# Routing of a token batch in 18 slots instead of 29, Pool's routing work ahead of its products, and the table of full blocks made during the first blocks

## The chip, the core and the metric

The kernel runs on one core of a Trainium2 chip. The core has five engines that each run their own instruction list in order: TensorE (PE in the profile, its weight loads PEld), VectorE (DVE), ScalarE (ACT), GpSimd (POOL) and SyncE (SP, which here only issues DMAs). Engines wait for each other on semaphores. The metric is device time in microseconds (us), lower is better.

## The reference

The input is 32 images of 16x16 pixels with 64 channels, which makes 8192 tokens. The block does two things.

```python
x = x + conv_attention(layernorm(x))      # 8 heads of 32, windows of 8x8 pixels, plus a 3x3 convolution of v, then w_out
t = layernorm(tokens(x))
logits = t @ Wg + bg                      # 8 experts
top_w, top_i = top_k(logits, 2); top_w = softmax(top_w)
out = x + sum over the two chosen experts e of top_w[e] * (gelu(t @ W1[e] + b1[e]) @ W2[e] + b2[e])   # hidden size 256
```

Which experts a token uses is known only after its logits, so the kernel sorts tokens by their pair of experts (28 pairs).

## The kernel before

**Attention.** The 8192 tokens are 64 tiles of 128, and 4 tiles make a group (16 groups, two images each). The program is written in slots: slot 4g+u belongs to tile u of group g. In one slot the stages of several tiles stand side by side: PE makes the scores of tile t (L1335), DVE takes maximum and difference (L1016, L1019), ACT the exponential (L744), DVE in the next slot the row sums and their reciprocals `rs` (L1024, L1027), Pool the normalised products `pn` (L604), PE two slots later transposes them (L1418) and a slot after that multiplies with the values (L1429). In slot u=3 of the next group PE adds the projection to the group's convolution (L1397), ACT copies the sum out as `ys` (L777), and in slot u=2 of the group after that DVE adds the residual (L1046, L1048) and takes statistics (L1051).

**Routing.** Each engine's routing work is interleaved in these slots. A batch b is two groups (in the kernel before, the last two batches are one group each). Its step s stands in slot `stats_slot(b) + PLANS[b][s]`, that is, so many slots after the batch's last statistics. The steps of a batch, in order: norm (Pool, L551 to L574), halves (ACT L659, L661; from batch 5 on partly DVE L986), low (Pool L579, later DVE L993), turned (PE transposes, L1286), xs (ACT, L671), gate (PE, L1298), gate_out (ACT, L678), logits, top, index, classes (DVE, L909 to L954), tanh (ACT), ranks (PE, L1315 and L1317), ranks_out (ACT, L692), weights and place (DVE, L962 to L977), and send (Pool, L590). place gives each token its row number; one send per tile is an indirect DMA that scatters the tile's 128 rows to `rows_hbm`, so there are 64 sends. place of a batch adds to a running count, so batches go in order.

**Blocks.** When all 64 sends have landed, SP reads blocks of 128 rows back, and 91 blocks run one after the other: 28 blocks with one per expert pair, then 63 possible full blocks whose experts are read from a table `tbu`. Per block PE does L1456, L1467, L1477, L1481, ACT the gelu (L817), DVE the weighting (`combine`), Pool an indirect DMA to the output (L626). Before the first block DVE computes the table, PE transposes it (L1450), DVE copies it to `tbu`.

Within a slot the order on an engine is the order of the code. On Pool, before the change:

```python
                        ins.then_inc(pn_ready, 1)
                        if real(nn):
                            normalise(nn, u)
                    for b, k in due("norm", g, u):
                        token_norm(b, k)
```

Of the kernel before, what the change touches and what calls it, by code (L numbers as in the profile page):

```python
# [20 lines left out]
P = 128  # L21
WT = WSZ * WSZ
NT = B * HI * WI // P
TG = 4
# [75 lines left out]
WINDOWS = 3  # L100


def stats_slot(b):
# [5 lines left out]
STEADY = dict(norm=(1, 2, 3), halves=(5, 6, 7, 8), low=(6, 8), turned=13, xs=14, gate=17, gate_out=18, logits=20, top=(21, 21),  # L109
              index=(21, 22), classes=(22, 23), tanh=24, weights=25, ranks=25, ranks_out=26, place=29,  # L110
              send=(29, 30, 31, 32, 33, 34, 35, 36))
PLANS = {b: STEADY for b in range(2)}
PLANS[2] = dict(STEADY, send=(29, 30, 30, 31, 31, 32, 32, 33))
PLANS[3] = dict(STEADY, classes=(22, 22), tanh=23, weights=24, ranks=23, ranks_out=23, place=24, send=(25, 25, 26, 26, 27, 27, 28, 28))
PLANS[4] = dict(norm=(1, 2, 3), halves=(5, 6, 7, 8), low=(6, 8), turned=13, xs=14, gate=15, gate_out=15, logits=16, top=(16, 16),
                index=(17, 17), classes=(18, 18), tanh=19, weights=19, ranks=19, ranks_out=19, place=20, send=(20, 20, 21, 21, 22, 22, 23, 23))
PLANS[5] = dict(norm=(1, 1, 1), halves=(2, 3, 4, 5), low=(4, 6), turned=8, xs=8, gate=9, gate_out=9, logits=10, top=(10, 11),
                index=(11, 11), classes=(12, 12), tanh=13, weights=13, ranks=13, ranks_out=14, place=14, send=(15, 15, 15, 16, 16, 16, 17, 17))
PLANS[6] = dict(norm=(1, 1, 1), halves=(2, 2, 3, 3), low=(3, 4), turned=5, xs=5, gate=6, gate_out=6, logits=6, top=(6, 6),
                index=(7, 7), classes=(7, 7), tanh=8, weights=8, ranks=8, ranks_out=9, place=9, send=(10, 10, 11, 11, 12, 12, 13, 13))  # L120
PLANS[7] = dict(norm=(1, 1, 1), halves=(2, 2), low=(3,), turned=4, xs=4, gate=5, gate_out=5, logits=5, top=(5,),
                index=(5,), classes=(6, 6), tanh=6, weights=6, ranks=7, ranks_out=7, place=7, send=(9, 9, 9, 9))
PLANS[8] = dict(norm=(1, 1, 1), halves=(2, 2), low=(2,), turned=3, xs=3, gate=3, gate_out=3, logits=3, top=(4,),
                index=(4,), classes=(4, 4), tanh=4, weights=4, ranks=5, ranks_out=5, place=5, send=(6, 6, 6, 6))
# [24 lines left out]
def program(nc, x, w_q, w_k, w_v, w_local, b_local, w_out, b_out, wg, bg, w1, b2, w2b1, cst, cst16, rows_hbm, out):  # L149
    ctx = ExitStack()  # L150
    with ctx:
# [322 lines left out]
        def _(pool):  # L474
# [119 lines left out]
            def body(g):  # L594
                nn = sh(g, 2)
                for u in range(TG):
                    t, v = tile(g, u)
# [13 lines left out]
                    for b, k in due("norm", g, u):  # L611
                        token_norm(b, k)
                    for b, k in due("low", g, u):
                        if b < LATE:
                            low_half(groups(b)[k])
                    for b, k in due("send", g, u):
                        send(b, k)
# [15 lines left out]
        def _(act):  # L633
# [82 lines left out]
            def body(g):  # L716
                nxt = sh(g, 1)
                for u in range(TG):
                    if real(nxt):
                        if u == 1:  # L720
# [3 lines left out]
                            if is_step(nxt, 0):  # L724
# [4 lines left out]
                                           src.rearrange("p (m y c) -> p m y c", m=IG, y=HI)).then_inc(xsp_ready, 1)  # L729
                        if u in (2, 3):  # L730
# [59 lines left out]
                    for b, k in due("xs", g, u):  # L790
                        second_xs(b)
                    for b, k in due("gate_out", g, u):
                        gate_out(b)
# [4 lines left out]
                    for b, k in due("ranks_out", g, u):  # L798
                        ranks_out(b)
# [21 lines left out]
        def _(dve):  # L821
# [328 lines left out]
            dve.wait_ge(tb_done, 1)  # L1150
            nc.vector.tensor_copy(tbu[:], turn[X16][0:3, 0:DYN + 1]).then_inc(table_ready, 1)
            dve.wait_ge(table_ready, 1)
# [30 lines left out]
            for j in range(BLOCKS):  # L1183
                combine(j)
                while taken < 2 * DYN and taken * BLOCKS < (j + 3) * 2 * DYN:
                    take_weights(taken // 2, taken % 2)
                    taken += 1

        @block.tensor
        def _(pe):  # L1190
# [75 lines left out]
            def window_read(g):  # L1266

                for b in range(LATE):
# [4 lines left out]
                    if b < WINDOWS and 4 * g - 1 <= stats_slot(b) + PLANS[b]["ranks"] <= 4 * g + 2:  # L1273
                        wait(pe, rank_ready, b + 1)
# [27 lines left out]
            def ranks(b, g):  # L1302
# [4 lines left out]
                if b < WINDOWS:  # L1307
                    wait(pe, x1_ready, at(sh(g, -2), 2, 2))
                else:
                    wait(pe, a_ready, PAIRS * NG)  # L1310
# [9 lines left out]
            def body(g):  # L1320
                nxt, prv, prv2 = sh(g, 1), sh(g, -1), sh(g, -2)
                for u in range(TG):
# [25 lines left out]
                    if u == 1:  # L1348
                        if real(prv):
# [8 lines left out]
                            last.then_inc(conv_done, 1)  # L1358
                        if real(nxt):
# [6 lines left out]
                    if u == 2:  # L1366
                        if real(nxt):
# [4 lines left out]
                            do_a(nxt, 0)  # L1372
                            do_a(nxt, 1)
# [70 lines left out]
                    for b, k in due("ranks", g, u):  # L1444
                        ranks(b, g)
            steps(body, -1, LAST)

            pe.wait_ge(tb_ready, 1)
# [38 lines left out]
            for j in range(BLOCKS + 1):  # L1487
# [4 lines left out]
                if j > 0:  # L1492
                    ffn2(j - 1)
# [37 lines left out]
```

## Time and profile before

| what | value |
|---|---|
| time, median of 3 runs | 539.33 us (538.46 to 540.79) |
| the profiled execution's own time | 541.26 us |
| its span, first to last instruction | 539.5 us |
| PE busy | 448.4 us, 83% |
| DVE busy | 386.5 us, 72% |
| ACT busy | 348.4 us, 65% |
| POOL busy | 312.3 us, 58% |
| mean granted TensorE clock | 0.915 of full speed |

Shares of the span mix stages with different limits: attention to about 329 us, a stretch without blocks to 386 us, and the blocks. The granted clock has two levels, 1.00 (2.4 GHz) and 0.50 (1.2 GHz).

### The profile page before, as it was taken

How to read it: one execution, taken by the hardware profiler on the slowest of the kernel's cores; microseconds unless marked ns; L12 is line 12 of the kernel's file. 1: busy time of each engine (PE TensorE's matmuls, PEld its weight loads, DVE VectorE, ACT ScalarE, POOL GpSimd, SP SyncE). 2: the span in 40 equal slices, each digit the busy share in tenths (PEclk: the TensorE clock that was granted, in tenths of full speed). 3: DMA queues.
4: the chain of work that ended last, by engine and by line, in shares of the span. 5: the costliest groups of instructions: out<-in, count | busy, mean ns of one | idle time of the engine just before them, and what ended most of it. 6: DMA issues, size and time to landing. Idle time of an engine off the chain costs nothing.

```text
span 539.5 us, 12901 instructions
## 1 busy us (share of the span) xinstructions
PE 448.4 (83%) x4081; PEld 337.6 (63%) x4081; DVE 386.5 (72%) x1283; ACT 348.4 (65%) x940; POOL 312.3 (58%) x484
## 2 busy tenths in 40 slices
PE   5999999899999999999969765100399999999981
PEld 5475656566666666575646542100399999999981
DVE  4889888786668869979759946636057777778760
ACT  3566676696786876966757442210359998988970
POOL 4044344746546365687674587777236667676661
PEclk9999999999999999999979986555569999999996
DMA  8709000000000000000000001111212223232300
GB/s 245 163 18 238 2 1 1 2 2 1 1 2 2 1 1 2 16 12 19 14 16 12 26 21 47 40 36 51 75 39 67 56 62 79 67 78 66 79 15 1
DMA packets 36170, 22.60 MB, mean 42 GB/s; under 512 B 13536, under 2 KB 33755, under 8 KB 36104
## 3 DMA queue, kind: packets, MB, share of 16 engines
q1 hardware_dynamic: 30312, 14.77, 11.7%
q0 software_dynamic: 4960, 6.72, 3.8%
q8 instruction: 34, 0.56, 0.4%
q10 hardware_dynamic: 832, 0.28, 0.2%
q14 instruction: 32, 0.26, 0.2%
HBM read 12.94 MB, written 9.27 MB: 41 GB/s over the span
## 4 chain that ended last, share of the span: by engine, by line
PE 51%; issue 14%; DVE 13%; POOL 12%; ACT 5%; DMA 2%; SPq 1%; POOLq 0%; ACTq 0%
PE bank L1481 16%; PE bank L1467 8%; POOL rows_hbm L590 7%; PE bank L1335 6%; PE bank L1429 5%; PE bank L1397 3%; PE bank L1418 3%; PE bank L1262 3%; DVE mx L1016 3%; PE bank L1356 2%; POOL pn L604 2%; DVE sm L1024 2%; DVE sc L1019 1%; DVE bd L1038 1%; PE bank L1456 1%
## 5 line engine op out<-in xcount | busy, mean ns | idle before, releaser
L604 POOL TENSOR_TENSOR pn<-pe_,rs 128x256 f32<-128x256 f32 x128 | 78.0, 629 | 133.4 <-DVE rs L1027 125.8
L626 POOL DMA_INDIRECT out<-zs x91 | 89.7, 986 | 58.3 <-issue 30.8
L590 POOL DMA_INDIRECT rows_hbm<-rowb,posu x64 | 64.4, 1007 | 18.8 <-issue 17.7
L744 ACT ACTIVATE pe_<-sc 128x512 f32<-128x512 f32 x64 | 40.6, 634 | 47.9 <-DVE sc L1019 47.8
L1335 PE MATMUL bank<-bd,aa 128*64 128x128 f32 x1024 | 70.9, 281 | 0.5 <-ACT aa L737 0.5
L1429 PE MATMUL bank<-pt,bt 128*128 128x256 f32 x256 | 67.8, 389 | 3.5 <-ACT zs L757 3.5
L1335 PEld LDWEIGHTS bank<-bd,aa 128*64 128x64 f32 x1024 | 55.4, 138 | 19.2 <-issue 12.8
L1016 DVE TENSOR_REDUCE mx<-bank 128x8 f32<-128x512 f32 x64 | 43.7, 683 | 25.3 <-PE bank L1335 24.7
L1176 DVE SCALAR_TENSOR_TENSOR zs<-bank,zs 128x64 f32<-128x64 f32 x91 | 25.7, 282 | 41.1 <-PE bank L1481 39.3
L1429 PEld LDWEIGHTS bank<-pt,bt 128*128 128x128 f32 x256 | 44.8, 195 | 7.2 <-ACT pt L752 3.7
L1019 DVE TENSOR_TENSOR sc<-bank,mx 128x512 f32<-128x512 f32 x64 | 44.3, 692 | 2.2
L737 ACT ACTIVATE aa<-bank 128x512 f32<-128x512 f32 x64 | 35.1, 600 | 14.8 <-PE bank L1262 14.8
L1418 PE MATMUL bank<-ident,pn 128*128 128x128 f32 x256 | 40.3, 281 | 3.6 <-POOL pn L604 3.3
L1024 DVE TENSOR_REDUCE sm<-pe_ 128x8 f32<-128x512 f32 x64 | 43.2, 675 | 0.0
L752 ACT COPY pt<-bank 128x512 f32<-128x512 f32 x64 | 36.9, 576 | 8.4 <-PE bank L1418 8.4
L817 ACT ACTIVATE aa<-bank,rowb 128x128 f32<-128x128 f32 x120 | 37.9, 375 | 6.4 <-PE bank L1467 2.3
L659 ACT ACTIVATE rowb<-rowb,nm,rstd 128x64 f16<-128x64 f32 x64 | 27.0, 447 | 22.8 <-POOL nm L574 22.8
L757 ACT COPY zs<-bank 128x512 f32<-128x512 f32 x64 | 37.9, 592 | 5.3 <-PE bank L1429 5.0
L817 ACT ACTIVATE aa<-bank,wrec 128x128 f32<-128x128 f32 x112 | 35.6, 377 | 8.2 <-PE bank L1467 5.2
L1418 PEld LDWEIGHTS bank<-ident,pn 128*128 128x128 f32 x256 | 29.0, 143 | 17.3 <-issue 10.5
L1356 PE MATMUL bank<-xsp,cv 128*128 128x512 f16 x144 | 37.0, 402 | 0.0
L806 ACT COPY zs<-bank 128x128 f16<-128x128 f16 x91 | 24.2, 266 | 17.0 <-PE bank L1456 17.0
(245 smaller groups left out, 1062.2 us busy)
## 6 DMA issues: line engine op xcount, KB each, us to landing
zs<-rows_hbm SPq DMA_DIRECT2D x91, 66.0 KB
wloc<-in_L_conv_w_local SPq DMA_DIRECT2D x2, 1152.0 KB, 9.0
rows_hbm<-zrow SPq DMA_DIRECT2D x1, 1914.0 KB, 14.5
x_sb<-in_x SPq DMA_DIRECT2D x3, 512.0 KB, 9.6
out<-zs POOLq DMA_INDIRECT x91
wloc<-in_L_ffn_W SPq DMA_DIRECT2D x2, 512.0 KB, 6.1
rows_hbm<-rowb,posu POOLq DMA_INDIRECT x64, 2.3
wrec<-in_w2b SPq DMA_DIRECT2D x1, 520.0 KB, 4.3
```

The costliest lines, as they stand in the source:

```text
L590: nc.gpsimd.indirect_dma_start(out=rows_hbm, out_offset=bass.IndirectOffsetOnAxis(ap=posu[:, t:t + 1], axis=0), in_=rowb[:, t], in_offset= ...
L604: ins = nc.gpsimd.tensor_tensor(pn[:, v % 2, :].rearrange("p (a y k c) -> p a k y c", a=PAIRS, k=2, c=WSZ)[:, :, k], pe_[:, v % 2].rearran ...
L626: nc.gpsimd.indirect_dma_start(out=out, out_offset=bass.IndirectOffsetOnAxis(ap=idx_j, axis=0), in_=ob[:, j % LANES], in_offset=None, boun ...
L817: nc.scalar.activation(hh[:, j % 2, q], hidb[j % 2][x][:, k * P:(k + 1) * P], ACT.Gelu, scale=1.0 / (XS * WS), bias=weights_of(j)[:, x, R_ ...
L1016: nc.vector.tensor_reduce(mx[:, v % 2], src, axis=AX.X, op=ALU.max).then_inc(mx_ready, 1)
L1019: nc.vector.tensor_tensor(sc[:, v % 2], src, mx[:, v % 2].unsqueeze(2).broadcast_to([P, HEADS, WT]), ALU.subtract).then_inc(sub_ready, 1)
L1024: nc.vector.reduce_sum(sm[:, v % 2], pe_[:, v % 2], axis=AX.X).then_inc(sum_ready, 1)
L1335: last = nc.tensor.matmul(dots[v % 2][w * WT:(w + 1) * WT, pr * P:(pr + 1) * P], aa[:, b, pr, w * TG * WT + v * WT:w * TG * WT + (v + 1) * ...
L1356: last = nc.tensor.matmul(attb[:], cv[:, k].rearrange("p a c -> p (a c)"), rhs, start=(k == 0), stop=False, skip_group_check=True)
L1418: last = nc.tensor.transpose(ptb[:, pr * P:(pr + 1) * P], pn[:, v % 2, pr * P:(pr + 1) * P], ident[:])
L1429: last = nc.tensor.matmul(zo[:, :, :, w, :], bt[:, t % 2, 2 * v + w], pt[:, v % 2, :, w * WT:(w + 1) * WT], start=True, stop=True)
L1481: last = nc.tensor.matmul(o[:, x * C:(x + 1) * C], hh[:, j % 2, q], weights_of(j)[:, x, R_W2 + k * C:R_W2 + (k + 1) * C], start=False, sto ...
```

## The change

1. All batches are two groups, so there are 8 instead of 9. The table of slots is new: a steady batch's place stands 17 slots after its statistics and its sends in slots 18 to 25, in place of 29 and 29 to 36. Batch 5's eight sends are all in slot 72, batch 6's in 76, batch 7's in 78.
2. On Pool, norm, low and send of a slot stand ahead of the slot's products, no longer behind them. On ACT, xs and gate_out of batches 0 to 4 stand first in their slot, and ranks_out of batches 0 to 3 behind the copy `xsp`. On PE, ranks of batches 0 to 3 stand in slot u=1 behind the convolution, and write another part of the bank.
3. The transposition of the table stands behind the second block's step on PE, and DVE's copy to `tbu` behind the first `combine`.

```diff
-BATCH = [(2 * b, 2) for b in range(NG // 2 - 1)] + [(NG - 2, 1), (NG - 1, 1)]
+BATCH = [(2 * b, 2) for b in range(NG // 2)]
...
-STEADY = dict(norm=(1, 2, 3), halves=(5, 6, 7, 8), low=(6, 8), turned=13, xs=14, gate=17, gate_out=18, logits=20, top=(21, 21),
-              index=(21, 22), classes=(22, 23), tanh=24, weights=25, ranks=25, ranks_out=26, place=29,
+STEADY = dict(norm=(1, 2, 3), halves=(4, 5, 6, 7), low=(6, 8), turned=9, xs=10, gate=10, gate_out=11, logits=11, top=(12, 12),
+              index=(13, 13), classes=(13, 14), tanh=15, ranks=15, ranks_out=15, weights=16, place=17,
...
 def rank_words(b):
-            n = TG * BATCH[b][1] + 1
-            return turn[XT][:, P:P + n * CLS] if b < WINDOWS else turn[X16][:, 0:n * CLS]
+            return turn[X16][:, 2 * P:2 * P + (TG * BATCH[b][1] + 1) * CLS]
...
                 for u in range(TG):
+                    for b, k in due("norm", g, u):
+                        token_norm(b, k)
+                    for b, k in due("low", g, u):
+                        if b < LATE:
+                            low_half(groups(b)[k])
+                    for b, k in due("send", g, u):
+                        send(b, k)
                     t, v = tile(g, u)
...
+                    for b, k in due("xs", g, u):
+                        if b <= 4:
+                            second_xs(b)
+                    for b, k in due("gate_out", g, u):
+                        if b <= 4:
+                            gate_out(b)
                     if real(nxt):
...
                             last.then_inc(conv_done, 1)
+                        for b, k in due("ranks", g, u):
+                            if b < 4:
+                                ranks(b, g)
                         if real(nxt):
...
                             do_a(nxt, 0)
+                            for b, k in due("ranks", g, 1):
+                                wait(pe, rank_ready, b + 1)
                             do_a(nxt, 1)
...
                 combine(j)
+                if j == 0:
+                    dve.wait_ge(tb_done, 1)
+                    nc.vector.tensor_copy(tbu[:], outb[1][0:3, 4 * P - DYN - 1:4 * P]).then_inc(table_ready, 1)
+                    dve.wait_ge(table_ready, 1)
...
                 if j > 0:
                     ffn2(j - 1)
+                if j == 1:
+                    pe.wait_ge(tb_ready, 1)
+                    nc.tensor.transpose(outb[1][0:3, 4 * P - DYN - 1:4 * P], tb[0:DYN + 1, 0:3], ident[0:DYN + 1, 0:DYN + 1]).then_inc(tb_done, 1)
```

Three places show how the instructions move. The names are the program's: `pn` the products, `vp`, `rstd` and `nm` the norm, `rows_hbm` the target of the sends; line numbers of the changed kernel differ from those of before.

Pool behind the last tile's product, before: norm of batch 6, sends, norms of the two single groups, sends.

```order
L604 TENSOR_TENSOR pn<-pe_,rs 128x32x8 x2
L551 TENSOR_TENSOR vp<-st 128x8
...
L574 TENSOR_TENSOR nm<-vp,rstd 128x8
L590 DMA rows_hbm<-rowb,posu 237568x132 x11
L551 TENSOR_TENSOR vp<-st 128x4
...
L590 DMA rows_hbm<-rowb,posu 237568x132 x12
...
L590 DMA rows_hbm<-rowb,posu 237568x132 x18
L626 DMA out<-zs 8192x64 x91
```

The same place in the changed kernel:

```order
L606 TENSOR_TENSOR pn<-pe_,rs 128x32x8 x2
L546 TENSOR_TENSOR vp<-st 128x8
...
L569 TENSOR_TENSOR nm<-vp,rstd 128x8
L585 DMA rows_hbm<-rowb,posu 237568x132 x4
L546 TENSOR_TENSOR vp<-st 128x8
...
L569 TENSOR_TENSOR nm<-vp,rstd 128x8
L585 DMA rows_hbm<-rowb,posu 237568x132 x24
L621 DMA out<-zs 8192x64 x91
```

Of the 64 sends, 41 stood behind the last product, and 28 do now; one norm of the last batch takes the place of two.

Pool around slots 55 to 57, where batch 5's norm stands, before: the whole norm is in one piece behind a product.

```order
L604 TENSOR_TENSOR pn<-pe_,rs 128x32x8 x2
L529 TENSOR_TENSOR hl<-xn,hl 128x4x64
L551 TENSOR_TENSOR vp<-st 128x8
...
L574 TENSOR_TENSOR nm<-vp,rstd 128x8
L590 DMA rows_hbm<-rowb,posu 237568x132
L604 TENSOR_TENSOR pn<-pe_,rs 128x32x8 x2
```

The same place in the changed kernel:

```order
L606 TENSOR_TENSOR pn<-pe_,rs 128x32x8 x2
L524 TENSOR_TENSOR hl<-xn,hl 128x4x64
L546 TENSOR_TENSOR vp<-st 128x8
...
L561 TENSOR_TENSOR vp<-vp 128x8
L585 DMA rows_hbm<-rowb,posu 237568x132
L606 TENSOR_TENSOR pn<-pe_,rs 128x32x8 x2
L564 TENSOR_SCALAR vp<-vp 128x8
...
L569 TENSOR_TENSOR nm<-vp,rstd 128x8
L585 DMA rows_hbm<-rowb,posu 237568x132
L606 TENSOR_TENSOR pn<-pe_,rs 128x32x8 x2
```

A product now stands between the norm's parts, and the halves that need its result stand in slots 58 and 59, where they stood in 56 to 59.

PE around a steady batch's ranks (`oh,seq` makes the ranks, `bd,aa` the scores), before: behind the last slot of a group.

```order
L1429 MATMUL bank<-pt,bt 128x32x8 x2
L1298 MATMUL bank<-wg_hl,xs 128x16 x8
L1315 MATMUL bank<-oh,seq 128x252
L1317 MATMUL bank<-oh,seq 128x224
...
L1317 MATMUL bank<-oh,seq 128x28
L1335 MATMUL bank<-bd,aa 64x128 x8
```

The same batch's ranks in the changed kernel:

```order
L1337 MATMUL bank<-bd,aa 64x128 x8
L1358 MATMUL bank<-xsp,cv 128x512 x9
L1317 MATMUL bank<-oh,seq 128x252
L1319 MATMUL bank<-oh,seq 128x224
...
L1319 MATMUL bank<-oh,seq 128x28
L1368 MATMUL bank<-ident,hl 128x128 x4
L1425 MATMUL bank<-ident,pn 128x128 x4
```

The ranks now stand behind the convolution and ahead of the four transposes that start the next group's input.

## Rows read from the trace of the kernel before

**Rows 1.** The chain that ended last: start us, us, what.

```profile
381.22 2.41 DMA rows_hbm<-rowb,posu
384.89 1.86 DMA zs<-rows_hbm
```

**Rows 2.** Pool in order of time: start us, us, operation [idle before <-releaser].

```profile
304.38 1.44 POOL L604 TENSOR_TENSOR pn<-pe_,rs 128x256 f32<-128x256 f32 x2
...
313.86 1.43 POOL L604 TENSOR_TENSOR pn<-pe_,rs 128x256 f32<-128x256 f32 x2
315.26 0.20 POOL L551 TENSOR_TENSOR vp<-st 128x8 f32<-128x8 f32 x1
...
320.56 1.08 POOL L590 DMA_INDIRECT rows_hbm<-rowb,posu  x1 [0.55 <-issue]
...
349.71 1.17 POOL L590 DMA_INDIRECT rows_hbm<-rowb,posu  x1 [0.30 <-issue]
...
381.22 0.97 POOL L590 DMA_INDIRECT rows_hbm<-rowb,posu  x1 [0.30 <-issue]
```

**Rows 3.** PE in order of time, same columns.

```profile
278.87 0.61 PE L1438 MATMUL bank<-xsp,both 128*128 128x512 f16 x1 [4.09 <-ACT xsp L728]
...
304.17 1.09 PE L1335 MATMUL bank<-bd,aa 128*64 128x128 f32 x16
...
322.57 2.04 PE L1429 MATMUL bank<-pt,bt 128*128 128x256 f32 x4 [3.49 <-ACT zs L757]
325.29 3.57 PE L1397 MATMUL bank<-zs,wvo 128*64 128x512 f32 x8 [0.67 <-ACT zs L757]
332.23 1.03 PE L1286 MATMUL bank<-ident,rowb 128*128 128x128 f16 x8 [3.37 <-DVE rowb L993]
...
347.74 0.42 PE L1315 MATMUL bank<-oh,seq 128*128 128x252 f16 x1
...
386.19 0.29 PE L1456 MATMUL bank<-ident,zs 128*128 128x128 f16 x1 [11.36 <-DMA zs<-rows_hbm]
```

**Rows 4.** Stretches: length, busy us (instructions) of PE, PEld, DVE, ACT, POOL, clock, DMA.

```profile
124.28:141.44 17.16, 17.16 (x141) 11.16 (x140) 12.06 (x26) 10.89 (x21) 12.08 (x28) 1.00 0.00 1
158.70:175.87 17.17, 17.17 (x144) 11.16 (x141) 13.87 (x44) 10.98 (x22) 11.50 (x27) 1.00 0.01 2
175.87:193.91 18.04, 17.70 (x151) 11.50 (x149) 14.88 (x47) 16.57 (x40) 7.64 (x13) 1.00 0.01 1
230.10:247.27 17.17, 17.17 (x144) 11.16 (x141) 14.19 (x30) 10.36 (x22) 14.24 (x29) 1.00 0.04 14
247.27:267.28 20.01, 18.10 (x151) 11.38 (x149) 17.93 (x67) 16.68 (x40) 13.51 (x20) 1.00 0.06 18
267.28:291.22 23.94, 19.85 (x143) 12.71 (x141) 16.39 (x45) 12.98 (x28) 15.83 (x31) 0.86 0.04 13
386.19:400.30 14.11, 13.78 (x94) 13.33 (x94) 4.71 (x16) 8.67 (x30) 2.91 (x3) 0.50 0.28 68
```

**Rows 5.** ACT in order of time, columns as in rows 2.

```profile
277.31 0.77 ACT L659 ACTIVATE rowb<-rowb,nm,rstd 128x64 f16<-128x64 f32 x2 [4.95 <-POOL nm L574]
...
334.79 0.27 ACT L678 COPY gx<-bank 128x128 f32<-128x128 f32 x1 [0.36 <-PE bank L1298]
```

**Rows 6.** DVE in order of time, columns as in rows 2.

```profile
305.38 0.48 DVE L974 TENSOR_TENSOR cnt<-cnt,rk 128x28 f32<-128x28 f32 x1
...
341.71 0.22 DVE L909 SCALAR_TENSOR_TENSOR lg<-gx,bg_sb 128x64 f32<-128x64 f32 x1
...
342.78 0.97 DVE L986 TENSOR_SCALAR xn<-rowb,rstd,nm 128x64 f32<-128x64 f32 x4
...
346.55 0.39 DVE L954 TENSOR_TENSOR oh<-cid,cst_sb 128x224 f16<-128x224 f32 x1
...
350.07 0.19 DVE L974 TENSOR_TENSOR cnt<-cnt,rk 128x28 f32<-128x28 f32 x1
...
351.01 0.17 DVE L977 CAST posu<-pos 128x8 uint32<-128x8 f32 x1
```

More of the change, by code:

```diff
@@ L112 @@
[L112 to L124, printed above, removed]
+STEADY = dict(norm=(1, 2, 3), halves=(4, 5, 6, 7), low=(6, 8), turned=9, xs=10, gate=10, gate_out=11, logits=11, top=(12, 12),
+              index=(13, 13), classes=(13, 14), tanh=15, ranks=15, ranks_out=15, weights=16, place=17,
+              send=(18, 19, 20, 21, 22, 23, 24, 25))
@@ new lines @@
+PLANS = {b: STEADY for b in range(3)}
+PLANS[3] = dict(STEADY, send=(18, 19, 20, 20, 21, 21, 22, 22))
+PLANS[4] = dict(STEADY, top=(12, 12), index=(12, 12), classes=(13, 13), tanh=14, ranks=14, ranks_out=14, weights=15, place=15,
+                send=(16, 16, 17, 17, 18, 18, 18, 18))
+PLANS[5] = dict(norm=(2, 2, 3), halves=(4, 4, 5, 5), low=(5, 6), turned=7, xs=7, gate=8, gate_out=8, logits=9, top=(10, 10),
+                index=(10, 10), classes=(10, 10), tanh=12, ranks=12, ranks_out=12, weights=13, place=13, send=(18,) * 8)
@@ L127, in parts @@
+PLANS[6] = dict(norm=(2, 2, 2), halves=(6, 6, 7, 7), low=(7, 8), turned=9, xs=9, gate=10, gate_out=10, logits=10, top=(11, 11),
+                index=(11, 11), classes=(11, 11), tanh=12, ranks=12, ranks_out=12, weights=13, place=13, send=(14,) * 8)
+PLANS[7] = dict(norm=(1, 1, 1), halves=(2, 2, 3, 3), low=(3, 4), turned=4, xs=5, gate=5, gate_out=5, logits=5, top=(6, 6),
+                index=(6, 6), classes=(6, 6), tanh=7, ranks=7, ranks_out=7, weights=7, place=7, send=(8,) * 8)
 def parts(b, step, g, u):
@@ L610, in body @@
                             normalise(nn, u)
[L611 to L617, printed above, removed]
             steps(body, 0, LAST)
@@ L729, in body @@
                                            src.rearrange("p (m y c) -> p m y c", m=IG, y=HI)).then_inc(xsp_ready, 1)
+                            for b_, k in due("ranks_out", g, u):
+                                ranks_out(b_)
                         if u in (2, 3):
@@ L790, in body @@
                     for b, k in due("xs", g, u):
-                        second_xs(b)
+                        if b > 4:
+                            second_xs(b)
                     for b, k in due("gate_out", g, u):
-                        gate_out(b)
+                        if b > 4:
+                            gate_out(b)
                     for b, k in due("halves", g, u):
@@ L1306, in ranks @@
                 wait(pe, rank_ready, b)
[L1307 to L1310, printed above, removed]
+                wait(pe, a_ready, min(at(sh(g, 1), PAIRS, 0), PAIRS * NG))
                 if b == 0:
@@ L1444, in body @@
                     for b, k in due("ranks", g, u):
-                        ranks(b, g)
+                        if b > 3:
+                            ranks(b, g)
             steps(body, -1, LAST)
-            pe.wait_ge(tb_ready, 1)
             pe.wait_ge(rank_ready, NB)
-            nc.tensor.transpose(turn[X16][0:3, 0:DYN + 1], tb[0:DYN + 1, 0:3], ident[0:DYN + 1, 0:DYN + 1]).then_inc(tb_done, 1)
             def rows_t(j):
```

10 lines of the change are left out of this document (2 added, 8 removed).

## Prediction

> **What bounds the kernel now.** I read the chain of waits first, from its end. The blocks cannot start before the last send has landed: that send leads to the read of the first block [rows 1], and PE, idle for 11.36 us, starts its first block product at 386.19 [rows 3]. Next, Pool's timeline before that point: the last tile's product ends at 315.29, batch 6's norm and its issue gap take until 320.56, and from there to 381.22 Pool only issues sends and two more norms, one send every 1.27 us or so (0.97 and a gap of 0.30) [rows 2]. So from the last score product at 304.17 [rows 3] to the first block at 386.19 there are 82.0 us, and Pool's 41 sends fill most of them. Routing steps of DVE, ACT and PE lie beside them. The blocks, 386.19 to 539.5, are 153.3 us that the change leaves alone.
>
> Before 304.17 the attention groups set the pace. The stretches in rows 4 are cut where a group's first score product starts (groups 6, 8, 9, 12, 13, 14): 17.2 us where PE is busy throughout, 18.0 and 20.0 where DVE is busy for 14.9 and 17.9 us of them, and 23.9 in group 14. There all engines stand: ACT waits 4.95 us for batch 5's norm on Pool [rows 5], PE 4.09 us behind it [rows 3], and the granted clock falls to a mean of 0.86 [rows 4].
>
> **Attention after the change.** *Start.* Batch 0's eight transposes (1.03 us at half clock [rows 3], half that at full) move from group 6 to group 5, so group 6 starts at about 124.8 instead of 124.28.
>
> *Groups 6 to 13.* DVE's routing per batch stays the same, but the slots spread it: in group 13 of before, place, top, index and classes meet in neighbouring slots; now logits, top, index and the first half of classes fall into the even group, the second half, weights and place into the odd one. DVE has 12.06 us per group without routing and 12.06 + 2.13 and + 5.87 with it (groups 6, 12, 13 [rows 4]), so evened out it has 12.06 + 4.0 = 16.1 in each. That lies between group 9 (14.88, which took 18.04) and group 13 (17.93, which took 20.01), but PE's own work is 17.17 to 17.70 [rows 4] and ACT's halves and xs are spread too. I take 17.75 per group, 35.5 per pair; the bounds are 34.9 (PE alone) and 37.2 (groups 12 and 13 as they are). Four pairs: 142.0, to 266.8.
>
> *Sends ahead of products.* On Pool the sequence is cyclic: product, normalise, norm, low, send, next product. Moving the loop's first half ahead of the product shifts each step by one slot and changes no neighbour, so by itself it costs nothing. Its cover is Pool's wait for `rs`: Pool is busy 14.24 of 17.17 us in group 12, where sends and a norm already meet [rows 4]. With that cover gone, each send would cost 1.3 us.
>
> *Groups 14 and 15.* Batch 5's norm ends one product later, but its halves follow two slots later than before, so the stop of group 14 goes, and with it the half clock. DVE still has batch 4's top, index and classes and batch 5's halves there: like group 13, I take 20.0 (bounds 17.4 and 23.9). Three more tiles take 12.0 (before 304.17 - 291.22 = 12.95). Last score product at 298.8, 5.4 earlier.
>
> *ranks, xs, gate_out.* The same instructions at other places. ranks now waits for classes of the slot before, in front of the transposes for the next group. PE reaches it behind a whole slot and the next one's scores and convolution; DVE's half of classes has that time. The trace has no such wait; its bounds are 0 and the 4.09 us of PE's longest one in attention [rows 3]. I take 0, as DVE only has to be no later than PE's next scores, which wait for DVE anyway; the other end is a rival.
>
> **The drain after the change.** Every step from the last score product on:
>
> 1. Last product on Pool ends 10.5 later (before 315.29 - 304.17 = 11.1): 309.3.
> 2. Batch 6's norm and the gap, 320.56 - 315.26 = 5.3, then 4 sends of 1.28: Pool is free at 319.7.
> 3. The last group's statistics. In before, the projection ends at 328.86, 13.6 after the last product, with 3.49 and 0.67 of PE waits for `zs` copies, which stood behind halves waiting for the norm [rows 3]; those halves now stand two slots behind the last copy, so 9.4 are left. ys, transposes, two sums and statistics follow, five pieces that I estimate at 0.5 each (like pieces take 0.27 to 1.03 in rows 3, 5 and 6); at full clock the projection is half its 3.57, so 10.2 to 11.9. I take 11: 320.3, hardly later than Pool is free.
> 4. The last norm, 5.3 with its gap: first of batch 5's sends at 325.6, batch 6's turn at 325.6 + 8 x 1.28 = 335.8.
> 5. Is batch 6's place done by then? One batch's chain, from before: transposes to gate_out 332.23 to 335.06, 2.8; logits to classes 341.71 to 346.94 less a foreign 0.97, 4.3; ranks to place 347.74 to 351.18, 3.4 [rows 3, 5, 6]; 10.5 in sum, 11 with the low half. Between its parts DVE does the last batch's halves (2 x 0.97) and low halves, after waiting for the norm (325.1), and PE its transposes: place at about 336.4. Batch 7 follows by 8: 344.4, before its sends' turn at 336.5 + 10.2 = 346.7.
> 6. So 16 sends from 336.5; the last starts at 355.7. From the last send to the first block product it was 386.19 - 381.22 = 4.97: 360.7.
>
> **Blocks.** 153.3 as before. The table's transposition and copy leave a stretch where PE idled (11.36 us) and stand beside the first blocks; the second block's output waits for them. At most one handover, about 0.5 us, hidden by PE's half-clock start (386.19 to 400.30 at 0.50 [rows 4]); I take 0. That start returns, since PE stays nearly idle in the drain.
>
> **Sum.** 360.7 + 153.3 = 514.0 span; own time lies 541.26 - 539.5 = 1.8 above it: 515.8, 25.5 below 541.26. The median of before is 539.33, 1.9 under its profiled execution: 513.8, rounded to **514**. Of the gain 5.4 come from attention and 20.1 from the drain.
>
> **A page against it.** DVE's sum L974 took 0.48 us beside a Pool product (304.38 to 305.82) and 0.19 beside a send (349.71 to 350.88) [rows 2, 6]: products hold it up, sends do not. The Trainium skill, page "SBUF — State Buffer", section "SBUF: two separate sides", says that DVE and GpSimd share one pair of ports as an exclusive lock, held for a whole instruction, when DVE has two SBUF inputs and the GpSimd operation reads SBUF; by that rule, the trace agrees for products. Were sends to lock as well, moving them among the tiles would be paid on DVE; that is a rival below.
>
> **Rivals.**
>
> - *The old pace stays.* Groups with sends keep the pace of groups 12 and 13: 37.2 per pair, because it was Pool and ACT and not DVE's lumps. For it: in group 13 ACT is busy 16.68 us, and norm's parts, 5.3 us in one piece, now stand one product earlier beside two or three sends. Against: group 12, with sends and a norm, took 17.17. Four pairs cost 6.8 more: 520.6. Chance 0.20.
> - *Faster.* PE sets every group (34.9 per pair, 2.4 less), group 14 takes 17.4 (2.6 less), and the drain stays at full clock for longer (1.7 less): 507. Chance 0.12.
> - *Sends hold DVE.* The 13 sends that move in front of the last product (36 for 23) and the 23 that move earlier cost attention up to 1.28 each on DVE: 13 x 1.28 = 16.6 more, 530.4. Against: the 0.19 above. Chance 0.04.
> - *The chain and not Pool.* Batch 6 and 7's steps, with each handover late, set the end: 5 more, 519. This is a case inside the forecast's range.
> - *Slower: ranks stops PE.* In front of the next group's transposes, a wait for classes stops XT, `bd` and so the next scores, as in group 14, where 4.09 us of PE wait and the half clock behind it made 23.94 of 17.17, 6.8 lost. Once per batch, for batches 0 to 3: 27.2 more, 541.0, which is +0.3%; above 7.1 per batch (28.4 in all) it is slower by more than 0.5%. For it: the wait is now in mid-slot. Against: DVE's classes end near PE's arrival, so a wait of 1 us, not 4. Chance 0.04.
> - *No gain.* Sends land early but something else holds the first block at 386: the chain shows nothing else there. Chance 0.02.
>
> **Numbers.** Forecast 514, own range 508 to 519, chance 0.58. With the faster case and the old pace it is 0.90; the range 505 to 526 cuts a little from both ends and holds 0.82. A measurement here can tell about 0.5% (2.7 us) from no change; faster by more than that: the forecast, its neighbours and the lock case, 0.93; within: 0.04; slower: 0.03.
>
> **What would show it.** Sends stand evenly among products from group 8 on, about 36 of 64 before the last product; group 14 near 20 us with the clock at 1.00; groups 6 to 13 at 17.2 to 18.3. The last norm starts within 1 us of the last statistics. The 16 last sends run without a gap, after one of about 1 us ahead of batch 6's; PE's first block at about 361. Wrong, if PE shows waits over 1 us ahead of the ranks products, if DVE's small operations lengthen beside sends, if Pool waits long for a place in the drain, or if the first two blocks wait for the table.

## The result and the profile after

The changed kernel takes 520.87 us (median of 10 executions, 517.21 to 530.14), the kernel before 540.44 us (median of 10 beside it): ratio 0.9647, 95% interval 0.9604 to 0.969. The forecast was 514 with a range of 505 to 526; its own, narrower range, 508 to 519, was missed. Of the cases it priced, "the old pace stays" (520.6) comes nearest.

The changed kernel was profiled twice, and the two executions agree in attention and drain but not in how long the first blocks run at half clock. The rows are from the second (own time 520.45, span 518.65), which lies at the median. Ratios are taken from fast executions alone and medians from all, so the two need not agree to the last per cent.

The chain that ended last still leads over the last send and the read of the first block (start, us, what), 22 us earlier than in [rows 1]:

```profile
358.96 2.28 DMA rows_hbm<-rowb,posu
362.50 1.94 DMA zs<-rows_hbm
```

Pool in order of time (start, us, operation, idle before and its releaser), to be read against [rows 2]:

```profile
311.82 1.22 POOL L606 TENSOR_TENSOR pn<-pe_,rs 128x256 f32<-128x256 f32 x2
313.01 0.20 POOL L546 TENSOR_TENSOR vp<-st 128x8 f32<-128x8 f32 x1
...
318.30 1.11 POOL L585 DMA_INDIRECT rows_hbm<-rowb,posu  x1 [0.32 <-issue]
...
323.24 0.29 POOL L546 TENSOR_TENSOR vp<-st 128x8 f32<-128x8 f32 x1
...
328.63 1.14 POOL L585 DMA_INDIRECT rows_hbm<-rowb,posu  x1 [0.62 <-issue]
...
339.82 0.97 POOL L585 DMA_INDIRECT rows_hbm<-rowb,posu  x1 [0.80 <-DVE posu L983]
...
358.96 0.97 POOL L585 DMA_INDIRECT rows_hbm<-rowb,posu  x1 [0.30 <-issue]
```

Batch 6's norm starts at 313.01, behind the last product; four sends of batch 4 follow, then the last norm (323.24), and from 328.63 on 24 sends with one gap above the usual 0.30, of 0.80 ahead of batch 6's first. So 28 sends stand behind the last product, and 36 ahead of it.

PE in order of time, first in groups 8 and 9, then from the last score product on, same columns, against [rows 3]:

```profile
171.76 0.66 PE L1425 MATMUL bank<-ident,pn 128*128 128x128 f32 x4 [0.79 <-POOL pn L606]
...
185.48 0.28 PE L1317 MATMUL bank<-oh,seq 128*128 128x252 f16 x1 [0.98 <-DVE oh L960]
...
303.00 1.09 PE L1337 MATMUL bank<-bd,aa 128*64 128x128 f32 x16
...
323.52 1.04 PE L1291 MATMUL bank<-ident,rowb 128*128 128x128 f16 x8 [2.92 <-DVE rowb L999]
...
343.33 0.39 PE L1317 MATMUL bank<-oh,seq 128*128 128x252 f16 x1 [4.74 <-DVE oh L960]
...
363.88 0.26 PE L1462 MATMUL bank<-ident,zs 128*128 128x128 f16 x1 [19.32 <-DMA zs<-rows_hbm]
```

Two waits are new in attention: PE stands 0.98 us ahead of ranks (1.22, 0.98, 1.55 and 1.54 in groups 7, 9, 11 and 13), and 0.79 us for Pool's product in the first slot of group 8 (0.46 and 0.45 in groups 10 and 12, 1.64 in 14). PE reaches the first block 19.32 us after its last work, and 22.3 us earlier than before.

Stretches: length, then busy us (instructions) of PE, PEld, DVE, ACT and POOL, clock, DMA; groups 6, 8, 9, 11 and 14, all of groups 6 to the last score product, and the first blocks at half clock, against [rows 4]:

```profile
124.59:141.50 16.91, 16.91 (x143) 10.98 (x141) 13.71 (x46) 12.48 (x26) 9.48 (x23) 1.00 0.00 1
160.62:178.54 17.92, 17.13 (x143) 10.96 (x141) 15.05 (x51) 12.48 (x26) 13.52 (x28) 1.00 0.04 12
178.54:197.41 18.87, 17.89 (x150) 11.62 (x149) 17.77 (x47) 14.98 (x35) 13.71 (x20) 1.00 0.05 16
215.00:234.45 19.45, 17.90 (x151) 11.62 (x150) 18.31 (x53) 14.98 (x35) 14.28 (x21) 1.00 0.05 15
271.47:290.24 18.77, 17.13 (x143) 10.96 (x142) 15.77 (x60) 12.43 (x26) 14.15 (x28) 1.00 0.05 17
...
363.88:380.80 16.92, 16.56 (x110) 15.88 (x111) 5.64 (x21) 9.63 (x34) 4.05 (x4) 0.50 0.24 60
```

```profile
124.59:303.00 178.41, 168.72 (x1411) 109.93 (x1409) 158.51 (x477) 129.83 (x283) 124.41 (x215) 1.00 0.04 14
```

Group 14 fell from 23.94 to 18.77 and keeps full clock. The groups before it did not become 17.75 each: an even one with sends takes 17.6 to 17.9, an odd one 18.9 to 19.5, and each has 0.5 to 1.6 us in which PE is not busy, which are the two waits above. Groups 6 to 13 took 143.0 us before (124.28 to 267.28 in [rows 4]) and take 146.9 now (124.59 to 271.47), so there the change loses 3.9 us; that attention ends sooner at all is due to group 14.

In the other profiled execution the same stretch of first blocks stayed at 1.2 GHz for 33.7 us:

```profile
363.56:397.30 33.74, 33.42 (x220) 32.73 (x221) 11.64 (x41) 17.74 (x65) 9.90 (x10) 0.50 0.18 48
```

Its span is 526.3 us with the first block at 363.56, the other's 518.65 with it at 363.88: all of the 7.7 us between them lies in the blocks (162.7 against 154.8).

### The profile page after: what moved, and what is told of

It is laid out like the page before. It is cut to its first block, busy times and chain, and to the rows that moved or that the text cites. A ratio compares the mean times of both kernels' runs of the same rounds, so it can differ in the third digit from the quotient of the medians.

```text
span 526.3 us, 12853 instructions
## 1 busy us (share of the span) xinstructions
PE 451.3 (86%) x4080; PEld 342.9 (65%) x4080; DVE 389.6 (74%) x1262; ACT 349.1 (66%) x936; POOL 312.2 (59%) x471
## 4 chain that ended last, share of the span: by engine, by line
PE 53%; DVE 20%; POOL 11%; issue 11%; ACT 2%; DMA 2%; SPq 1%; POOLq 0%; ACTq 0%; DVEq 0%
PE bank L1487 17%; PE bank L1473 9%; PE bank L1337 5%; PE bank L1436 5%; POOL rows_hbm L585 5%; DVE mx L1022 3%; PE bank L1425 3%; DVE sm L1030 3%; PE bank L1269 3%; PE bank L1358 3%; PE bank L1404 3%; POOL pn L606 2%; DVE bd L1044 2%; DVE topi L930 1%; PE bank L1462 1%
## 5 line engine op out<-in xcount | busy, mean ns | idle before, releaser
L585 POOL DMA_INDIRECT rows_hbm<-rowb,posu x64 | 65.0, 1016 | 20.1 <-issue 18.0
L1436 PE MATMUL bank<-pt,bt 128*128 128x256 f32 x256 | 65.9, 380 | 0.3 <-ACT zs L760 0.3
L1436 PEld LDWEIGHTS bank<-pt,bt 128*128 128x128 f32 x256 | 43.6, 190 | 3.8 <-issue 0.5
L740 ACT ACTIVATE aa<-bank 128x512 f32<-128x512 f32 x64 | 34.9, 596 | 13.6 <-PE bank L1269 13.6
L1425 PEld LDWEIGHTS bank<-ident,pn 128*128 128x128 f32 x256 | 28.0, 140 | 21.1 <-issue 11.4
L1487 PE MATMUL bank<-wrec,aa 128*128 128x64 f32 x224 | 39.1, 333 | 0.0
L1462 PE MATMUL bank<-ident,zs 128*128 128x128 f16 x91 | 21.3, 234 | 19.7 <-DMA zs<-rows_hbm 19.7
```

The costliest lines, as they stand in the source:

```text
L585: nc.gpsimd.indirect_dma_start(out=rows_hbm, out_offset=bass.IndirectOffsetOnAxis(ap=posu[:, t:t + 1], axis=0), in_=rowb[:, t], in_offset= ...
L1425: last = nc.tensor.transpose(ptb[:, pr * P:(pr + 1) * P], pn[:, v % 2, pr * P:(pr + 1) * P], ident[:])
L1436: last = nc.tensor.matmul(zo[:, :, :, w, :], bt[:, t % 2, 2 * v + w], pt[:, v % 2, :, w * WT:(w + 1) * WT], start=True, stop=True)
L1487: last = nc.tensor.matmul(o[:, x * C:(x + 1) * C], hh[:, j % 2, q], weights_of(j)[:, x, R_W2 + k * C:R_W2 + (k + 1) * C], start=False, sto ...
```

## The experiments

All run beside the kernel before. "Attention" below is the time from group 6's first score product to the last score product, "drain" from there to the first block product: 178.41 and 60.9 us in the changed kernel.

**The changed kernel again**, as a base.

> The changed kernel once more, beside the experiments, to read it in another execution. Theory (attention as in the first profile, the drain as forecast, and the stretch of half clock at the first blocks differing from one execution to the next): last score product at 302 to 303, first block product at 363 to 364, own time 516 to 530 according to when the clock rises. Rival (the executions differ in attention): last score product moves by more than 3 us with the time.

521.34 us (520.42 to 529.77), ratio 0.9604 [0.9549, 0.9658]. It is the execution that the rows above show.

**Ranks later.** The products move to the end of their slot, and their copies behind the `zs` copies.

```diff
-                        for b, k in due("ranks", g, u):
-                            if b < 4:
-                                ranks(b, g)
                         if real(nxt):
...
                     for b, k in due("ranks", g, u):
-                        if b > 3:
-                            ranks(b, g)
+                        ranks(b, g)
```

> PE's ranks of batches 0 to 3 stand at the end of slot u=1, behind the products that feed the next group, and ACT's ranks_out behind that slot's copies. Theory (PE's wait for classes ahead of ranks, about 1.5 us in each odd group, is what attention lost against the forecast): the wait goes, odd groups fall from 18.9 to 19.4 to about 18.0, attention is 4 to 5 us shorter, ratio to the kernel before about 0.956. Rival (DVE is full in these slots and the wait only shows it): odd groups stay at 19.0 or more, ratio 0.962 to 0.967.

No wait is left ahead of ranks in attention, and odd groups fall to between 18.2 and 18.5; groups 8 and 9:

```profile
162.15:180.06 17.91, 17.12 (x142) 10.95 (x141) 15.15 (x51) 12.48 (x26) 13.61 (x28) 1.00 0.04 12
180.06:198.28 18.22, 17.95 (x150) 11.68 (x149) 17.54 (x47) 14.96 (x35) 13.59 (x20) 1.00 0.05 16
```

Attention is 174.96, 3.4 us shorter, where the four waits had been 5.3 us together and 4 to 5 were expected. The time is 521.35 (512.42 to 528.37), ratio 0.9481 [0.9411, 0.955]: the profiled execution ran its blocks at half clock until 399.0, and the executions lie 16 us apart, so that the median hides what the stretches show.

**The table first again.** Part 3 of the change undone: transposition and copy stand ahead of the first block.

```diff
+            pe.wait_ge(tb_ready, 1)
             pe.wait_ge(rank_ready, NB)
+            nc.tensor.transpose(outb[1][0:3, 4 * P - DYN - 1:4 * P], ...).then_inc(tb_done, 1)
```

> Only the table's transposition and copy go back ahead of the first block. Theory (both lie in PE's idle stretch before the first block, and beside the first blocks otherwise): no change against the changed kernel, ratio 0.962 to 0.967, first block product within 0.5 us of 363.6. Rival (the table was on the path): 0.5 to 1.5 us slower, ratio about 0.967.

521.25 us, ratio 0.9584 [0.9533, 0.9636], drain 60.9 as in the changed kernel. PE in order of time, the table's transposition and the first block:

```profile
351.43 0.27 PE L1457 MATMUL bank<-ident,tb 64*3 64x64 f32 x1 [5.45 <-DVE tb L1155]
365.32 0.29 PE L1463 MATMUL bank<-ident,zs 128*128 128x128 f16 x1 [13.62 <-DMA zs<-rows_hbm]
```

The table is done 13.6 us before the first block can start; where it stands is worth nothing, as forecast.

**Pool's order undone.** Norm, low half and sends behind the product and normalise of their slot, in the same slots.

```diff
-                    for b, k in due("norm", g, u):
-                        token_norm(b, k)
...
                         if real(nn):
                             normalise(nn, u)
+                    for b, k in due("norm", g, u):
+                        token_norm(b, k)
```

> The changed kernel with one part undone: norm, low half and sends stand behind Pool's product and normalise of their slot again, in the same slots. Theory (the place in the slot matters only where norm or low half feeds an engine that waits): batch b's low half comes one product later, PE waits 2 to 4 us per batch ahead of the turned transposes, and groups 6 to the last score product become 8 to 16 us longer than the changed kernel's 178.4. Rival (the cyclic order hides the shift, priced at nothing in the prediction): within 1 to 2 us of 178.4, and the late products behind norm's first part, 3.1 to 3.5 us behind the row sums in the first slot of groups 8, 10 and 12, come nearer to their row sums.

538.57 us, ratio 0.9869 [0.9815, 0.9923]. Attention is 188.8, 10.4 us longer: the theory's case. The drain is 63.2, 2.3 longer, with 30 sends behind the last product in place of 28. Pool, ACT and PE in one slot at the end of group 11:

```profile
242.99 0.61 POOL L520 TENSOR_TENSOR hl<-xc,rstd 128x256 f16<-128x256 f32 x1
243.56 0.67 POOL L574 TENSOR_TENSOR rowb<-xn,rowb 128x256 f16<-128x256 f32 x1
```

```profile
244.94 1.01 ACT L666 COPY xs<-bank 128x1024 f16<-128x1024 f16 x1 [1.30 <-PE bank L1291]
```

```profile
244.29 0.62 PE L1291 MATMUL bank<-ident,rowb 128*128 128x128 f16 x8 [1.86 <-POOL rowb L574]
```

The low half ends at 244.23 and PE waits 1.86 us for it ahead of the turned transposes, in one slot; in the 78 us from 206 on, PE has two such waits, 3.7 us together, and ACT waits 5.6 us in two places for the norm as well. The rival is right on one thing: Pool's product in the first slot of groups 8 and 10 is 0.09 and 0.41 us behind its row sums in place of 3.50 and 3.17. It is an exchange, and the order of the change is the better side of it by 10 us of attention.

**Sends in their old slots.** Batches 0 to 4 send in the slots of before.

```diff
-              send=(18, 19, 20, 21, 22, 23, 24, 25))
+              send=(29, 30, 31, 32, 33, 34, 35, 36))
...
-                send=(16, 16, 17, 17, 18, 18, 18, 18))
+                send=(20,) * 8)
```

> The changed kernel with the sends of batches 0 to 4 in the slots they had before the change: 24 of 64 stand ahead of the last product and 40 behind it, in place of 36 and 28. Theory (sends among the tiles cost attention nothing, and Pool's backlog of sends sets the first block): group 6 to the last score product stays at 178 +- 1.5, the last send comes 12 x 1.28 = 15.4 us later, the first block product at about 379, the time near 536 and the ratio near 0.99. Rival (sends among the tiles lengthen DVE's class operations and cost attention): 178.4 becomes 175 to 176, and the time is 532 to 533.

532.57 us, ratio 0.9825 [0.978, 0.987]. From the last score product to the last send there are 69.9 us in place of 56.0: 14.0 for 12 sends, close to the 15.4 expected, and the first block comes at 375.56. This shows that the count of sends behind the last product sets the first block. Attention is 176.25, 2.2 us shorter, which is the rival's figure, but not for its reason. Groups 8 and 9, in which this kernel has no send yet:

```profile
160.44:177.35 16.91, 16.91 (x143) 10.97 (x141) 14.04 (x47) 12.48 (x26) 9.95 (x24) 1.00 0.00 1
177.35:196.47 19.12, 17.89 (x150) 11.61 (x149) 18.02 (x51) 14.98 (x35) 9.80 (x17) 1.00 0.01 1
```

For these two groups DVE is busy for 32.1 us in 98 instructions, against 32.8 for the same 98 in the changed kernel, which has seven sends there. The next run also has seven sends in these groups, in other slots, and takes the same 32.1 and the same 36.03 us as this one with none, so a send by itself does not lengthen DVE's work. The even group is the one that gets shorter: Pool's product in its first slot is 1.34 us late, with norm alone ahead of it, and PE does not wait.

**No send where norm stands.** The sends of batches 0 to 3 skip the first slot of an even group.

```diff
-              send=(18, 19, 20, 21, 22, 23, 24, 25))
+              send=(19, 20, 21, 22, 23, 24, 24, 25))
...
-PLANS[3] = dict(STEADY, send=(18, 19, 20, 20, 21, 21, 22, 22))
+PLANS[3] = dict(STEADY, send=(20, 20, 20, 21, 21, 21, 22, 22))
```

> The changed kernel with no send of batches 0 to 3 in the first slot of an even group, where norm's second part stands ahead of Pool's product too; those sends go one or two slots later. Theory (norm and a send together make the product 3.2 to 4.3 us late there, and PE waits 0.45 to 1.65 behind it): the product is 1.3 to 1.9 late, groups 8, 10 and 12 take 16.9 to 17.2 in place of 17.6 to 17.9, group 14 about 17.5 in place of 18.8, group 6 to the last score product 174 to 175 in place of 178.4, and the time is 516 to 518. Rival (two sends in one slot only move the late product): 178 +- 1.

517.12 us (514.66 to 518.66), ratio 0.9569 [0.9516, 0.9622]. Groups 8 and 9:

```profile
160.70:177.60 16.90, 16.90 (x142) 10.96 (x140) 14.03 (x47) 12.48 (x26) 12.18 (x26) 1.00 0.03 9
177.60:196.73 19.13, 17.90 (x150) 11.62 (x149) 18.02 (x51) 14.97 (x35) 13.79 (x21) 1.00 0.06 17
```

Even groups take 16.9 to 17.2 and group 14 takes 16.97, so the wait for the late product is gone; 2.0 us come back in the last three tiles (14.8 in place of 12.8), where PE now waits 1.76 ahead of one product's transposes. Attention is 176.55: the mechanism as expected, half the size. That the time still lies in the expected 516 to 518 is partly luck: in the profiled execution the half clock of the first blocks lasted only 11.5 us, and the blocks took 2.6 us less than in the changed kernel.

**Both.** Ranks later and no send where norm stands.

> The run before with the products of ranks of batches 0 to 3 at the end of their slot as well. Theory (both misses of the forecast in attention, PE's waits for classes and Pool's late products, are separate and add up): group 6 to the last score product in 171 to 172, the time is 513 to 515 and the ratio near 0.95. Rival (DVE's work in the odd groups sets the pace once PE's waits are gone): 173 to 175.

519.05 us (516.28 to 520.48), ratio 0.9605 [0.9564, 0.9647], its blocks at half clock until 379.4. Attention is 174.21, so 4.2 us of the expected 6 to 7. The rival's number, not its engine; groups 8 and 9:

```profile
159.78:176.68 16.90, 16.90 (x142) 10.96 (x141) 14.15 (x47) 12.48 (x26) 12.29 (x26) 1.00 0.03 9
176.68:195.15 18.47, 18.05 (x150) 11.68 (x149) 17.79 (x51) 14.96 (x35) 13.68 (x20) 1.00 0.05 16
```

PE is busy for 34.95 of the 35.37 us, and DVE 17.79 in the odd one: PE's own work is the floor. This is the pair of 35.5 that the forecast took.

**Added products against the half clock.** Four runs add products that nobody reads where PE idles in the drain, to see what the half clock in the blocks is worth: first 52 behind the last ranks (the expectation speaks of 48); then 9, 36, 18 and 80 in the gaps, the second time with ranks later; then 95 in place of the 80.

```diff
+            def keep_warm(n):
+                for k in range(n):
+                    nc.tensor.matmul(banks[0][:], cv[:, k % TAPS].rearrange("p a c -> p (a c)"), xsp[:, 0, :, 1:1 + HI, 2:2 + WI],
+                                     start=True, stop=True)
...
+            keep_warm(80)
             pe.wait_ge(rank_ready, NB)
```

> The changed kernel with 48 products of 128x512 without use on PE, behind the last ranks, in the stretch where PE waits for the last sends. Theory (the first blocks run at the lower clock because PE was idle before, and 14 to 34 us of it cost 7 to 16 us): the clock is up at or soon after the first block, blocks from the start 1.45 us apart, time 507 to 514, ratio about 0.945. Rival (the clock does not follow, or the blocks wait for something else at that point): within 2 us of the changed kernel, or slower by the end of the added products behind 363.6.

522.53 us, ratio 0.9621 [0.958, 0.9663]. The clock rose to 2.4 GHz during the added products (351.3); they ended at 360.4, PE idled 5.5 us, the clock fell at 364.9 and stayed down until 388.8. Nothing was gained.

> The changed kernel with 143 added 128x512 products on PE whose results nobody reads, put in the gaps of PE's drain (9, 36, 18 and 80 of them), to see what the half clock in drain and first blocks is worth. Theory (PE's idle stretches in the drain go before the half clock, and 17 to 34 us of blocks at half clock cost 8 to 17 us): the granted clock stays at 1.00 from the last score product through the blocks, the blocks take about 146 in place of 154 to 163, and the time is 507 to 512. Rival (the clock falls whatever PE does there): the added products run at half clock, delay the steps of the drain by up to 8 us, and the time is 525 or more.

522.19 us (514.2 to 523.94). Neither: the clock was at 1.00 through nearly all of the drain, and fell at 363.2 for 17.1 us. The end of the added products and the first block:

```profile
343.22 17.76 PE L1326 MATMUL bank<-xsp,cv 128*128 128x512 f16 x80
363.37 0.27 PE L1471 MATMUL bank<-ident,zs 128*128 128x128 f16 x1 [2.39 <-DMA zs<-rows_hbm]
```

They ran out 2.39 us too early. One of the four executions took 514.20 us at a mean clock of 0.984, where the profiled one has 0.972 and the run without a hole, below, 0.987; so there the clock can hardly have fallen at the blocks. The run with ranks later as well had the same hole:

> The run before with the products of ranks of batches 0 to 3 at the end of their slot as well, with their copies behind the zs copies. Theory (the two gains lie in different places and add up): 3.4 us off the attention groups beside the blocks at full clock, 503 to 509. Rival (what attention gains is given back in the drain): as the run before within 1 us.

527.02 us (518.84 to 528.61). Attention gained 3.4 us (175.0) as expected, but PE idled 2.61 us ahead of the first block, the clock fell at 361.9 and stayed down for 34.1 us. With 95 products at the end:

> The kernel with 143 added products, with 95 in place of 80 at the end (158 in all), so that PE has work until the first block's rows are there: in the runs with fewer, PE idled for the last 2.4 to 5.5 us ahead of the first block and the granted clock fell there again. Theory (the half clock of the first blocks comes from PE's idle time just ahead of them): the clock is 1.00 through the first blocks, these take about 146.5 in place of 154 to 163, the time is 510 to 514, and the executions lie within 4 us of each other. Rival (the clock falls where the blocks begin, whatever PE did ahead of them): half clock for 14 to 36 us from about 364 on, 520 or more.

515.72 us (514.61 to 516.38), ratio 0.9548 [0.95, 0.9596]. PE at the same place, and the blocks' stretch:

```profile
343.28 21.06 PE L1326 MATMUL bank<-xsp,cv 128*128 128x512 f16 x95
364.18 0.27 PE L1471 MATMUL bank<-ident,zs 128*128 128x128 f16 x2
```

```profile
364.18:380.00 15.82, 14.60 (x172) 13.65 (x171) 8.63 (x31) 13.92 (x51) 6.59 (x7) 1.00 0.28 69
380.00:502.90 122.90, 119.24 (x1470) 118.89 (x1469) 88.06 (x278) 106.58 (x406) 83.76 (x85) 1.00 0.23 62
```

Without idle time ahead of the first block the clock stays at 1.00 from there to 502.9, the blocks take 148.6 us, and the four executions lie within 1.8 us of each other. The theory's case: filling PE's idle time just ahead of the first blocks takes their half clock away. The time is 1.7 us above the expected 510 to 514, as the blocks at full clock were put at 146.5. In the block stretches profiled it cost 6 us where it lasted 16.9 us and 14 where it lasted 33.7.

**All of it.** Ranks later, no send where norm stands, and 158 added products.

> The run before with the 158 added products in PE's gaps of the drain. Theory: 7 us off the attention groups and about 8 off the blocks, 503 to 507, ratio near 0.935. Rival (the clock falls at the first blocks all the same): as the run before, 513 to 515.

510.47 us (509.91 to 511.41), ratio 0.9449 [0.9413, 0.9485]: faster than both kernels, by about 10 us than the changed one. Attention 174.3, first block at 359.56, and the clock at 1.00 through the blocks:

```profile
359.56:499.40 139.84, 133.84 (x1640) 132.53 (x1638) 96.48 (x309) 120.50 (x456) 91.45 (x91) 1.00 0.23 62
```

It missed the expected 503 to 507 because attention gave 4 us and not 7, and because the blocks take 148.6 at full clock, not 146.5.

## Why the prediction was right or wrong

By the span, the sum said 514.0 and the profile has 518.65. The difference is attention +4.4, drain -1.0, blocks +1.5, start -0.2. For the median the forecast took another 1.9 off, because the first median of before (539.33) lay that far below its profiled execution (541.26); the later ones (540.28 to 542.11) lie around it, so most of the rest of the 6.9 is that step. The sign of being wrong that the prediction named first, waits over 1 us ahead of ranks, is there in three of four batches.

**Attention, too short by 4.4 us: the term that failed.** Groups 6 to 13 took 146.9 in place of 142.0, group 14 took 18.77 in place of 20.0, and the last tiles 12.8 in place of 12.0. Three steps:

- *The wait ahead of ranks was priced at 0*, with bounds 0 and 4.09; it is 1.0 to 1.5 us per batch, and taking it away gave 3.4 us. "DVE's half of classes has that time" is what failed; the prediction's own rival spoke of "a wait of 1 us" and the sum left it out. DVE and then Pool in group 11 of the changed kernel show why DVE does not have that time:

```profile
216.02 0.16 DVE L943 TENSOR_TENSOR gs<-top 128x8 f32<-128x8 f32 x1
216.21 0.47 DVE L944 TENSOR_TENSOR gs<-first 128x8 f32<-128x8 f32 x1
216.60 0.15 DVE L945 TENSOR_TENSOR pair<-first 128x8 f32<-128x8 f32 x1
216.68 0.58 DVE L946 TENSOR_TENSOR pair<-first 128x8 f32<-128x8 f32 x1
...
220.19 0.57 DVE L949 SCALAR_TENSOR_TENSOR gs<-gs 128x8 f32<-128x8 f32 x1
220.69 0.16 DVE L950 TENSOR_SCALAR cid<-pair 128x8 f32<-128x8 f32 x1
220.88 0.52 DVE L952 SCALAR_TENSOR_TENSOR gs<-gs 128x8 f32<-128x8 f32 x1
221.32 0.15 DVE L953 TENSOR_TENSOR cid<-cid,pair 128x8 f32<-128x8 f32 x1
221.50 0.53 DVE L954 SCALAR_TENSOR_TENSOR cid<-cid,pair 128x8 f32<-128x8 f32 x1
```

```profile
216.03 0.62 POOL L519 TENSOR_TENSOR xn<-xc,rstd 128x256 f32<-128x256 f32 x1
216.62 0.62 POOL L520 TENSOR_TENSOR hl<-xc,rstd 128x256 f16<-128x256 f32 x1
...
219.51 1.23 POOL L606 TENSOR_TENSOR pn<-pe_,rs 128x256 f32<-128x256 f32 x2 [1.11 <-DVE rs L1033]
220.70 0.67 POOL L524 TENSOR_TENSOR hl<-xn,hl 128x256 f16<-128x256 f32 x1
221.34 0.67 POOL L574 TENSOR_TENSOR rowb<-xn,rowb 128x256 f16<-128x256 f32 x1
```

  Of the eight class operations of 128x8 with two inputs, five take 0.47 to 0.58 us, and each of these ends, to 0.05 us, where a Pool operation ends: L944 at 216.68 and Pool's L519 at 216.65, L946 at 217.26 and L520 at 217.24, L949 at 220.76 and the product at 220.74, L952 at 221.40 and L524 at 221.37, L954 at 222.03 and L574 at 222.01. The other three, L943, L945 and L953, take 0.15 to 0.16: each starts 0.01 or 0.02 us before a Pool operation does. By the Trainium skill, page "SBUF — State Buffer", section "SBUF: two separate sides", whichever of two such instructions starts first holds the shared ports for its whole length; the trace agrees. Over the four batches of these groups the five long operations average 0.47 to 0.58 us; in the kernel before, where Pool was mostly idle or sending beside the same work of batches 0 to 2, four of them averaged 0.15 to 0.21 and the fifth (L943 there) 0.38. That makes 1.6 us per batch. The cast ahead of them (L942, L936 before), with one input, went the other way, from 0.55 to 0.27, and ends with a Pool operation in both kernels; it takes back 0.3. DVE works without a wait from 205.35 to the end of the classes at 222.45, so no wait of DVE hides the difference. The prediction saw the lock at L974 [rows 2, 6] and left it out of this chain. That the lengthening is the whole wait was not tried by itself.
- *Sends ahead of products at 0.* Taken by itself the move is no loss; undone, the kernel loses 10.4 us, since norm and low half then come late for ACT and PE. But "shifts each step by one slot and changes no neighbour" is wrong for one slot in eight: norm's second part and a send now stand ahead of the product of the first slot of an even group, which comes 3.2 to 3.5 us behind its row sums, and PE waits 0.45 to 0.79 us for it. With the send elsewhere, even groups take 16.9 to 17.2.
- *DVE evened out at 16.1* did not come: 15.1 in group 8 and 17.8 in group 9. It did not set the pace either; with both waits removed, groups 8 and 9 take 35.37, PE busy for 34.95 of them. The forecast's pace was that of the kernel without these two waits, and attention without them is 174.2, against 174.0 forecast. Part of that agreement is luck: group 14 takes 17.0 there where 20.0 was forecast, and the last tiles 14.9 where it was 12.0. "The old pace stays" got a near time with half of its cause: Pool's norm beside sends is the second of the two waits, but ACT is busy 14.98 us in odd groups, not 16.68.

**Group 14** kept its clock at 1.00 and lost 5.2 us; forecast 3.9. ACT's wait for batch 5's norm, 4.95 us before, is gone, as the forecast had it; what is left is PE's 1.64 us for a product of Pool. No run tried this by itself.

**The drain** was right, step by step, from the last score product on (forecast, measured): last product's end 10.5, 10.0; Pool free 20.9, 20.2; statistics 21.5, 20.1; batch 5's first send 26.8, 25.6; batch 6's turn 37.7, 36.8, behind a wait of 0.80 for its place; batch 7's place 45.6, 43.5, ahead of its turn; last send 56.9, 56.0; first block 61.9, 60.9. So Pool's work behind the last product carries it. The 13 sends fewer are 16.6 of the 21.1 us at 1.28 each, near the 1.17 that the run with 40 shows; the rest comes with one norm of 5.4 us, with its gap, in place of two of 4.6, and a last product 1.1 us sooner, which were not tried by themselves. Of the gain of 20.8 us, by the profiled executions' own times, it gives 21.1, attention 1.2, and the blocks take 1.5 back.

**Blocks.** The table's 0 was right. The half clock came back, as foreseen, for 16.9 us and not 14.1; that it can last 33.7 in another execution of the same kernel, 8 us longer, was not foreseen, and it is most of the spread from 517 to 530.

## What to carry to other kernels

When work that DVE does in small two-input operations is moved, look which Pool instructions it now runs beside: those that ran at 0.15 to 0.21 us beside sends or an idle Pool take 0.5 beside Pool's own arithmetic, and a wait priced from the old rows comes out too small. A send among the tiles cost nothing where Pool had time (36.03 us for groups 8 and 9 with seven sends and with none), but not in the slot where another piece of Pool's work already stands ahead of what PE waits for. And where a stage ends with TensorE idle, its first microseconds at half clock in the next stage belong to the bill: judge such changes by stretches of the trace, since the clock's return can hide 3 us of gain in the total.

## What was not expected of the hardware

The granted clock fell when PE had stood idle for only the last 2.39 or 2.61 us ahead of the first block, after tens of microseconds at 2.4 GHz. With no such gap it did not fall in the two profiled executions, and the mean clock of all ten lies between 0.984 and 0.988; one execution of the kernel with the 2.39 us gap, without a trace, reached 0.984 too, so it is not shown that such a gap brings the fall each time. Once down, it stayed at 1.2 GHz while PE was busy with blocks, for between 11.5 us (no send where norm stands) and 36.5 us (ranks later), and two executions of the changed kernel differ in it, 16.9 and 33.7 us.
